# Attention plus mixture-of-experts layer: deeper row rings, a reordered setup, and one positive part moved from ScalarE to VectorE

**Profile.** One profiled execution on the slowest core, in us unless ns is written; L12 is line 12 of the kernel. 1 busy time (PEld: TensorE's weight loads), 2 busy tenths in 40 slices (PEclk: granted clock), 3 DMA queues, 4 the chain that ended last, 5 costly groups with the idle time before them and its releaser, 6 DMA issues.

```text
span 1938.2 us, 21725 instructions
## 1 busy us (share of the span) xinstructions
PE 1109.8 (57%) x6930; PEld 680.5 (35%) x6930; DVE 1021.0 (53%) x1930; ACT 870.4 (45%) x1339; POOL 718.1 (37%) x699
## 2 busy tenths in 40 slices
PE   5778878888882175224454435553655555525555
PEld 3344445445541032013233213332544444413333
DVE  1755655666642435654444447886343433346664
ACT  2054444545461234536566525444654655523333
POOL 5022231233232301743323355535244344346541
PEclk9588998989896566657667767766877777767778
DMA  4935643663406800222333354321122232232321
GB/s 90 142 68 84 105 85 54 105 108 68 56 24 181 241 23 14 99 96 73 125 99 106 113 189 159 130 87 55 44 84 80 66 92 72 66 114 82 90 79 44
DMA packets 151613, 178.72 MB, mean 92 GB/s; under 512 B 33192, under 2 KB 127683, under 8 KB 151374
## 3 DMA queue, kind: packets, MB, share of 16 engines
q1 hardware_dynamic: 134480, 124.71, 28.4%
q0 software_dynamic: 17024, 52.58, 8.8%
HBM read 100.12 MB, written 76.87 MB: 91 GB/s over the span
## 4 chain that ended last, share of the span: by engine, by line
DVE 19%; PE 14%; ACT 11%; DMA 10%; issue 9%; POOL 5%; SPq 2%; POOLq 0%; ACTq 0%; DVEq 0%
PE exp_ps L1917 5%; DMA xg<-xs_dram 5%; PE exp_ps L1939 4%; ACT ct L1442 3%; DMA xg<-xv_dram,ids 3%; POOL xg L1327 2%; ACT ct L1435 2%; DVE xs L1847 2%; DVE xs L1781 2%; DVE vs L1782 2%; DVE ct L1710 2%; DVE rb L1721 2%; PE exp_ps L1989 1%; DVE rb L1719 1%; SPq L1122 1%
## 5 line engine op out<-in xcount | busy, mean ns | idle before, releaser
L561 DVE TENSOR_REDUCE neg_max<-att_ps 128x1 f32<-128x512 f32 (+3 forms) x448 | 217.2, 533 | 74.5 <-PE att_ps L730 72.8
L499 ACT ACTIVATE probs<-att_ps 128x512 f32<-128x512 f32 x320 | 175.7, 610 | 171.5 <-PE att_ps L739 170.6
L1917 PE MATMUL exp_ps<-e_ident,xg 128*128 128x128 f32 x432 | 95.0, 405 | 253.2 <-DMA xg<-xs_dram 114.8
L1389 ACT CAST e_xT<-exp_ps 128x512 f16<-128x512 f32 x172 | 97.7, 591 | 295.2 <-PE exp_ps L1917 294.6
L1296 POOL TENSOR_TENSOR rb<-rb,ct 128x1024 f32<-128x1024 f32 x44 | 106.3, 2416 | 307.1 <-ACT ct L1452 306.8
L729 PE MATMUL att_ps<-k_stack,q_stack 96*128 96x512 bf16 (+3 forms) x512 | 163.1, 360 | 70.0 <-DVE neg_max L561 32.4
L1551 DVE TENSOR_TENSOR e_xT<-exp_ps,e_xT 128x512 f16<-128x512 f32 x172 | 115.1, 689 | 136.5 <-ACT e_xT L1389 135.7
L1917 PEld LDWEIGHTS exp_ps<-e_ident,xg 128*128 128x128 f32 x432 | 82.8, 216 | 259.7 <-DMA xg<-xs_dram 117.2
L2030 PE MATMUL exp_ps<-e_xT,w 128*128 128x128 f16 x432 | 108.9, 262 | 53.1 <-issue 52.9
L1327 POOL DMA_INDIRECT xg<-xv_dram,ids x72 | 71.4, 991 | 183.1 <-DVE rb L1721 165.9
L739 PE MATMUL att_ps<-q_stack,k_stack 98*128 98x512 bf16 (+3 forms) x512 | 125.8, 320 | 9.2 <-DMA q_stack<-max_parts 7.0
(11 more groups left out here) (265 smaller groups left out, 3008.1 us busy)
## 6 DMA issues: line engine op xcount, KB each, us to landing
rs_dram<-rb SPq DMA_DIRECT2D x18, 1024.0 KB, 4.9
parts_dram<-parts SPq DMA_DIRECT2D x48, 256.0 KB, 2.8
q_stack<-parts_dram SPq DMA_DIRECT2D x96, 128.0 KB, 7.0
k_stack<-parts_dram SPq DMA_DIRECT2D x96, 128.0 KB, 10.4
xs_dram<-zeros SPq DMA_DIRECT2D x18, 520.0 KB, 9.6
xg<-xs_dram SPq DMA_DIRECT2D x18, 520.0 KB, 6.0
...
```

The source lines that it names most:

```text
L499: nc.scalar.activation(probs[:, pair % 4, u, :], src, ACT.Exp).then_inc(free, 1)
L561: return v.tensor_reduce(out, scores, AX.X, ALU.max, negate=True)
L1917: last = t_.transpose(dst[:, t * P:(t + 1) * P], tiles(t), ident[:])
```

**Timings so far.**

- median of 3 runs: 1942.51 us (1933.39 to 1945.67)
- the profiled execution's own time: 1939.9 us
- its span: 1938.2 us
- mean granted TensorE clock: 0.759 of full speed
- busy: PE, DVE, ACT, POOL: 1109.8, 1021.0, 870.4, 718.1 us
- share of the span on the chain that ended last: DVE, PE, ACT, DMA, POOL: 19, 14, 11, 10, 5 %
- of these, the loads and gathers into the row ring: 5 % and 3 %

**Computes.**

```python
logits = _gelu(xf @ router_w1 + router_b1) @ router_w2 + router_b2
topk_p, topk_i = jax.lax.top_k(probs, K)            # K = 2 of E = 8 experts
for _ in range(ITERS):                              # 2, v starts at zero
    ctx = jnp.concatenate([integrated, v], axis=-1)
    shared_ctrl = _gelu(ctx @ shared_w1 + shared_b1) @ shared_w2 + shared_b2
    x_sh, v_sh = _inl(shared_ctrl, integrated, v, mu)
    ctrl = _experts(ctx_e, flat_idx, expert_w1, expert_b1, expert_w2, expert_b2)
    x_r, v_r = _inl(ctrl, x_e, v_e, mu)
    ...
refined = _gelu(integrated @ refine_w1 + refine_b1) @ refine_w2 + refine_b2
out = xf + integration_weight * refined
```

**Change tried.** Seven edits. (1) The ring of sorted rows in the first expert-order iteration grows from 3 to 5 buffers. (2) That of the second grows from 3 to 7, four of them in the dead velocity array `vs`; gathers are issued five quads ahead and wait for an `ew_done` two quads older than before. (3) The combine ring of the last stage grows from 8 to 24 tiles; DVE waits once per group (`pairs_moved`) and not once per tile. (4) The early list of loads takes in the router's second layer, its biases and the first-layer bias; the waits for the late list move: on DVE from before group 0 to group 2, on ACT from group 0 to group 1, on POOL and PE away. The weight split moves from group 0 to 2, the bias splits to 3, the refine splits to 4. POOL fills the constant blocks in its first instructions. (5) In the first expert-order iteration's routed quads ACT only takes the tanh; DVE takes the positive part from PSUM (`relus`) ahead of its absolute value, and frees the slot. (6) The refine weights and bias are multiplied by half the integration weight ahead of time, so that the product on POOL disappears; POOL adds bias and residual row beforehand (`residual`), and `take` adds that. (7) `combine2(g+2)` goes before `take(g)`.

```diff
-        CBS, CB2S = 6, 8
+        CBS, CB2S = 6, 24
+        B_RING, D_RING = 5, 7
...
+        iw_32 = rb_flat[:, 2560:2560 + D]
...
-        hl_all = view(xg_flat.bitcast(F16), 2 * 2064, 2 * GROUPS, TOK)
+        hl_all = view(xg_flat.bitcast(F16), 2 * 2096, 2 * GROUPS, TOK)
...
         def xg_it1(q):
-            at = (q % 3) * 2064
+            at = (q % B_RING) * NT * XW
             return xg_flat[:, at:at + NT * XW].rearrange("p (t n) -> p t n", t=NT)
 
         def xg_it2(q):
-            at = (q % 3) * 2064
-            return xg_flat[:, at:at + NT * 2 * D].rearrange("p (t n) -> p t n", t=NT)
+            i = q % D_RING
+            flat, at = (xg_flat, i * NT * 2 * D) if i < 3 else (vs_flat, (i - 3) * NT * 2 * D)
+            return flat[:, at:at + NT * 2 * D].rearrange("p (t n) -> p t n", t=NT)
 
         def cb1(t):
             return view(xg_flat, (t % CBS) * CBW, 2, 2 * D)
 
         def cb2(t):
-            return view(xg_flat, 2048 + (t % CB2S) * 2 * D, 2, D)
+            i = t % CB2S
+            return view(xg_flat, 2048 + i * 2 * D, 2, D) if i < 8 else view(vs_flat, (i - 8) * 2 * D, 2, D)
...
-        EARLY = 1 + 4 + 1 + 2 + 1 + 1 + 1 + 2 + 2 + 1
-        LATE = 1 + 1 + 2 + 2 + 1 + 1 + 2 + 2
+        EARLY = 1 + 2 + 1 + 4 + 1 + 1 + 1 + 2 + 1 + 2 + 2 + 1 + 2
+        LATE = 2 + 2 + 2 + 1 + 1
...
+            load(xs[:, 0:NT, 0:D], x_dram[0], x_full[0])
             load(mu[:], w["mu"].partition_broadcast(P), early_in)
-            load(xs[:, 0:NT, 0:D], x_dram[0], x_full[0])
+            load(wrh[:, :, 0:HID], w["router_w1"].rearrange("(c p) n -> p c n", p=P), early_in)
+            load(wrh[:, :, HID:P], w["halt_w1"].rearrange("(c p) n -> p c n", p=P), early_in)
+            load(w1_32[:, :, E * HID:], w["shared_w1"].rearrange("(c p) h -> p c h", p=P), early_in)
             for c in range(2 * KC):
                 load(w1_32[:, c, 0:E * HID].rearrange("p (e h) -> p e h", h=HID),
                      w["expert_w1"].rearrange("e (c p) h -> c p e h", p=P)[c], early_in)
-            load(w1_32[:, :, E * HID:], w["shared_w1"].rearrange("(c p) h -> p c h", p=P), early_in)
-            load(wrh[:, :, 0:HID], w["router_w1"].rearrange("(c p) n -> p c n", p=P), early_in)
-            load(wrh[:, :, HID:P], w["halt_w1"].rearrange("(c p) n -> p c n", p=P), early_in)
             load(rf1_32, w["refine_w1"].rearrange("(c p) n -> p c n", p=P), early_in)
             load(gate_in[:], w["shared_weight"].partition_broadcast(P), early_in)
+            load(b1_32, w["expert_b1"].rearrange("e h -> (e h)").unsqueeze(0), early_in)
+            load(b2rh[:, 0:E], w["router_b2"].partition_broadcast(P), early_in)
+            load(b2rh[:, E:E + 1], w["halt_b2"].partition_broadcast(P), early_in)
             with nc.allow_non_contiguous_dma(reason="biases as columns"):
                 load(mu_cols[:], w["mu"].rearrange("(c p) -> p c", p=P), early_in)
                 load(cols_raw[0:HID, 0:1], w["router_b1"].unsqueeze(1), early_in)
@@ -1138,23 +1144,20 @@
                 for r in range(2):
                     load(cols_raw[r * HID:(r + 1) * HID, 1:2], w["shared_b1"].unsqueeze(1), early_in)
                 load(cols_raw[:, 2:], w["refine_b1"].rearrange("(c p) -> p c", p=P), early_in)
+            sync.wait_ge(consts, 1)
+            load(w2rh[0:HID, 0:E], w["router_w2"], early_in)
+            with nc.allow_non_contiguous_dma(reason="a column"):
+                load(w2rh[HID:P, E:E + 1], w["halt_w2"], early_in)
             for g in range(1, GROUPS):
                 load(xs[:, g * NT:(g + 1) * NT, 0:D], x_dram[g], x_full[g])
-            sync.wait_ge(consts, 1)
-            load(w2rh[0:HID, 0:E], w["router_w2"], late_in)
-            with nc.allow_non_contiguous_dma(reason="a column"):
-                load(w2rh[HID:P, E:E + 1], w["halt_w2"], late_in)
-            load(b2rh[:, 0:E], w["router_b2"].partition_broadcast(P), late_in)
-            load(b2rh[:, E:E + 1], w["halt_b2"].partition_broadcast(P), late_in)
-            load(b2_32[0:E], w["expert_b2"], late_in)
-            load(b2_32[E:E + 1], w["shared_b2"].unsqueeze(0), late_in)
-            load(b1_32, w["expert_b1"].rearrange("e h -> (e h)").unsqueeze(0), late_in)
-            load(rf2_32, w["refine_w2"].rearrange("(c p) n -> p c n", p=P), late_in)
             for r in range(2):
                 load(w2_32[r * HID:(r + 1) * HID], w["expert_w2"].rearrange("e h n -> h e n"), late_in)
             for r in range(2):
                 load(w2s_32[r * HID:(r + 1) * HID, :], w["shared_w2"], late_in)
-
+            load(b2_32[0:E], w["expert_b2"], late_in)
+            load(b2_32[E:E + 1], w["shared_b2"].unsqueeze(0), late_in)
+            load(rf2_32, w["refine_w2"].rearrange("(c p) n -> p c n", p=P), late_in)
+            load(iw_32, w["integration_weight"].partition_broadcast(P), late_in)
...
             def load_sorted(q):
-                if q == 1:
+                if q == 2:
                     sync.wait_ge(ctrl_filled[1], uses(W_B) // 2)
-                if q >= 3:
-                    sync.wait_ge(ew_done, W_B + q - 3 + 1)
-                load(xg_it1(q), quad_rows(xs_dram, q), xg_full[q % 3])
+                if q >= B_RING:
+                    sync.wait_ge(ew_done, W_B + q - B_RING + 1)
+                load(xg_it1(q), quad_rows(xs_dram, q), xg_full[q % B_RING])
...
-            for q in range(3):
+                sync.wait_ge(pairs_moved[g], 16 * 2 * NT)
+            for q in range(B_RING):
                 load_sorted(q)
             for q in range(QUADS):
                 store_results(W_B + q, rs1_dram, q, 2 * D)
-                if q + 3 < QUADS:
-                    load_sorted(q + 3)
+                if q + B_RING < QUADS:
+                    load_sorted(q + B_RING)
...
+            g_.memset(hl_all[HID:P].rearrange("p (g a) n -> p g a n", a=2)[:, :, 1, :], 1.0).then_inc(const_step, 1)
...
-            pool.wait_ge(late_in, 16 * LATE)
...
             def gather_state(q):
-                if q >= 3:
-                    pool.wait_ge(ew_done, W_D + q - 3 + 1)
+                if q == 3:
+                    pool.wait_ge(ew_done, W_D)
+                if q >= D_RING:
+                    pool.wait_ge(ew_done, W_D + q - D_RING + 1)
                 for t in range(NT):
                     g_.indirect_dma_start(xg_it2(q)[:, t, :], None, xv_dram,
                                           IndirectOffsetOnAxis(ids[:, q * NT + t:q * NT + t + 1], 0)
-                                          ).then_inc(gx_full[q % 3], 16)
+                                          ).then_inc(gx_full[q % D_RING], 16)
 
             for g in range(GROUPS):
                 pool.wait_ge(xv_stored[g], 32)
             pool.wait_ge(comb_done, TILES)
-            for q in range(3):
+            AHEAD = D_RING - 2
+            for q in range(AHEAD):
                 gather_state(q)
             for q in range(QUADS):
                 products(W_D + q, xg_it2(q)[:, :, 0:D])
-                if q + 3 < QUADS:
-                    gather_state(q + 3)
+                if q + AHEAD < QUADS:
+                    gather_state(q + AHEAD)
 
 
             def gather2(t):
@@ -1345,23 +1352,26 @@
                 for k in range(2):
                     g_.indirect_dma_start(cb2(t)[:, k, :], None, rs2_dram,
                                           IndirectOffsetOnAxis(pos[:, 2 * t + k:2 * t + k + 1], 0)
-                                          ).then_inc(cb2_full[t % CB2S], 16)
+                                          ).then_inc(pairs_moved[t // NT], 16)
+
+            def residual(g):
+                pool.wait_ge(x1_full[g % 2], 16 * (g // 2 + 1))
+                g_.tensor_tensor(x1b[g % 2], x1b[g % 2], rf_b2.unsqueeze(1).to_broadcast([P, NT, D]),
+                                 ALU.add).then_inc(x1b_ready, 1)
 
             pool.wait_ge(ew_done, EWS)
             for i in range(2):
                 pool.wait_ge(rs_stored[i], 16 * stores_before(EWS, i))
-            for t in range(CB2S):
+            for t in range(2 * NT):
                 gather2(t)
-            pool.wait_ge(rf_in, 16 * 3)
+            pool.wait_ge(bias2_scaled, 1)
+            residual(0)
             for g in range(GROUPS):
-                for t in range(CB2S + g * NT, min(CB2S + (g + 1) * NT, TILES)):
-                    gather2(t)
-                pool.wait_ge(refined_taken, g + 1)
-                g_.tensor_tensor(res, res, iw.unsqueeze(1).to_broadcast([P, NT, D]),
-                                 ALU.mult).then_inc(refine_step, 1)
-                pool.wait_ge(refine_step, g + 1)
-                pool.wait_ge(x1_full[g % 2], 16 * (g // 2 + 1))
-                g_.tensor_tensor(res, res, x1b[g % 2], ALU.add).then_inc(res_ready, 1)
+                if g + 2 < GROUPS:
+                    for t in range((g + 2) * NT, (g + 3) * NT):
+                        gather2(t)
+                if g + 1 < GROUPS:
+                    residual(g + 1)
...
-                if g == 0:
+                if g == 1:
```

(57 more changed lines are left out.)

23 lines of the change are left out of this document (11 added, 12 removed).

**Estimate beforehand.** The prediction took late waits in each stage's loop, above all gathers waiting for row buffers, as the bound. Gains of 30 + 30 + 94 + 34 = 188 us off a 1938.2 span gave 1750, forecast 1754 us, range 1722 to 1798.

**Effect.** The kernel now needs 10.1% less time.

The changed kernel takes 1744.41 us (median of 4 runs, 1741.15 to 1748.04), the kernel before 1940.44 (1933.39 to 1945.67); the ratio is 0.8992, with a 95% interval from 0.8956 to 0.9029. The profiled execution took 1741.15 us with a span of 1739.2, 199.0 less than before. The forecast was 1754.

The account below looks back on a forecast made before the run.

Parts of the forecast that it names:

- What bounds it: Second expert-order iteration: gathers wait for the oldest of three row buffers; POOL idles 183 us, 166 for DVE's last velocity product.
- Setup: Router groups: earlier group 0 gains 8 us, group 0 to 1 29.6, split costs 6.5; 30 us gained (20 to 35).
- The early list: Setup: five more early loads, about half a microsecond of issue each, delay group 0 by 3 us (0 to 5).
- The split's return: Setup: the weight split comes back between groups 1 and 3, 15 us partly covered by idle time, costing 6.5 us.
- First iteration: First expert-order iteration: no late loads, positive part off ACT gains 0.45 a period; 12.55 us a period, 30 gained (20 to 50).
- Second iteration: Second expert-order iteration: gathers no longer wait for buffers, 0.7 us a quad charged; period 14.5, 94 us gained (69 to 106).
- Last stage: Groups 18.8 us apart, then 16.3; 39 gained, first take 9 later, end 4.9 shorter; 34 us gained (22 to 40).
- Stores: Second expert-order iteration: ACT's tanh waits for result stores, period 15.5, 17 us more, 1771; chance 0.15.
- Half gain: Setup and last stage give half: POOL holds DVE, splits don't fit their gaps; 30 us less gain, 1784; chance 0.12.
- Higher clock: Both expert-order iterations: PE gets its high clock more often, periods 11.4 and 13.8, 32 us less, 1722; chance 0.10.
- The ring does nothing: Second expert-order iteration: gathers still reach PE last behind POOL's products, the 94 us go, 1848; chance 0.04.
- slower: Second expert-order iteration: each gather waits for the previous landing, some 5 us each, period about 29, kernel 2000; chance 0.02.

Follow-up runs that it names:

- e1: Changed kernel with three row buffers and gathers three quads ahead in the second expert-order iteration, as before the change: 1842.59 us, 0.950 of the kernel before.
- e10: Changed kernel with five row buffers and gathers three quads ahead in the second expert-order iteration, instead of seven and five: 1745.75 us, 0.8985 of the kernel before.
- e5: Changed kernel with the first expert-order iteration's positive part back on ACT, five row buffers kept: 1752.4 us, 0.9026 of the kernel before.
- e9: Changed kernel, first expert-order iteration: ACT writes the full-precision gelu back to PSUM, where DVE's hidden-layer subtraction reads it: 1698.12 us, 0.8743 of the kernel before.
- e4: Changed kernel with three instead of five row buffers in the first expert-order iteration, positive part still on DVE: 1775.38 us, 0.9163 of the kernel before.
- e8: Changed kernel with the last stage's gathers issued one group earlier, those of group g+3 ahead of residual(g+1): 1739.49 us, 0.8958 of the kernel before.

**Why the prediction was right, step by step.**

**What bounds it.** Confirmed: the gather late for its buffer made the second iteration (e1 back at 20.06, e10 at 14.42 with the same distance).

**Setup, 30 forecast, 37.3 measured, above the 35 that ended its range.** The mechanism was right; the early list and the split's return were both taken too dear. The early list: I took 3 us for five more loads; the four loads of the expert weights were issued in 3.8 us where they had taken 5.9, and the list landed 16.0 us after the stage's start, not 15.6: 0.4. With POOL's hold as taken (the two subtractions 7.18 us instead of 5.02, I took 2) group 0 came 11.7 us earlier, where I had 8. The split's return: I took 6.5; the gap from group 2 to 3 is 15.1 against 9.8, 5.3. The rest is tenths in the other turns, and that I had rounded 31 down to 30.

**First iteration, 30 forecast, 28.0 measured.** 12.70 a period for 12.55. The positive part's 0.45 measured 0.48 (e5), the held subtraction stayed at 2.75 as named, and e9 shows it on the chain. The 0.15 us that the period lies over the forecast fits the clock: the turn of 13.0 us that I started from had a control of which the second half ran at the higher level (its eight matmuls took 2.46 us, its second tanh came 1.40 us behind the first), and in the changed kernel control takes 3.6 us and the second tanh comes 1.62 behind. I named the clock only as a gain. What was wrong besides is that I valued the edits one by one: by e4, moving the positive part gains nothing while the loads are on the loop.

**Second iteration, 94 forecast, 96.0 measured.** 14.41 for 14.5, the first turn 13.78 as the 13.76 before. The 0.7 us a quad that I charged for POOL's hold is there in the form named: the third velocity product at 3.25 us, the copy for the hidden layer at 1.08 instead of 0.28. What I hadn't seen is how much of the rest of the turn is TensorE's, with 2.48 us of it spent on reading numbers.

**Last stage, 34 forecast, 37.4 measured.** 125.4 us for 126.6 between the takes, 8.1 for 9 at the start, 5.0 for 4.9 at the end. My 18.9 us a turn comes out only with the 12.6 us from take(g-2) to finish(g-2), which the text leaves out, and 39, 9 and 4.9 make 34.9, not 34. That the stage beat the forecast is luck of one trace: by the nine others with it the gain is 31.5 to 34.6. The wait of `combine2` for the gathers behind POOL's residual was real, and worth 3.5 us or more (e8).

**Rivals.** *Stores:* ACT waited for none in the changed kernel's second iteration; on a chain of turns they stood in e9's first iteration. *Half gain:* no. *Higher clock:* it came in the second iteration, 0.90 for 0.76 on average, but a chain through ACT, DVE and the reading of numbers didn't shorten with it. In the first iteration it didn't come for control, which ran at the lower level, wholly or for the most part, in 17 of 18 quads. *The ring does nothing* and *slower:* gathers took 0.99 and 0.96 us each. The 29 us of the slower case don't follow from its terms: four gathers at 5 us and 5.8 us of products make 25.8.

**The sum.** The span came out 11 us shorter than the 1750 forecast: 7.3 of the setup, 3.4 of the last stage, 2 of the second iteration and 0.4 of the untouched stages, less 2 of the first iteration. The median came out 9.6 under, since it lies 3.3 us above the profiled execution, where I had put 2.
